# Laying the first steps of the FFN layers among the second attention's last tile

## The chip, the cores and the metric

The kernel runs on the 8 cores of one Trainium2 chip. There is no exchange between the cores: each computes its share of the rows alone. The metric is device microseconds of the slowest core, so a gain counts only if the core that ends last has it.

## What is computed

Four sequences of 1024 tokens and 128 channels go through two layers.

```
x  = x + attention0(norm(x)) + quantized_linear(norm(x))
xn = norm(x)
x  = x + attention1(xn) + ffn_layers(xn)
```

`attention1` is a linear attention with 16 heads of 64: a running state per head, a gate, an RMS norm of each head's output, a product with `Wo`. `ffn_layers` is a stack of 6 layers, each of a local attention (window 32, 16 heads of 64, l2-normed and rotated queries and keys) and a gated feed-forward block. What matters for the change: `attention1` and `ffn_layers` both start from `xn`, and neither reads the other's result. They meet only in the last sum.

## The kernel before

**Cores and parts.** Two cores share a sequence. Even cores run the first part (`PLANS[0]`, `plan.first == 0`: tiles 0 to 4 of 128 tokens), odd cores the second part (`PLANS[1]`: tiles 5 to 7, with more work on earlier tiles for the state and the windows). The program of each engine is written out by hand in order, one branch for each part, and semaphores join the engines.

**Phases.** `l0_phase` is the first layer. `l1_attn_phase` is the second attention, one tile after another (`outs` tiles in a part). `l1_ffn_phase` is the 6 layers: a list of steps, one for each layer and tile (30 in the first part, 27 in the second). `store_phase` adds and stores.

**The last tile of the second attention.** TensorE runs the outputs of the tile (`output(c)`, with the products `out(c)` of the tile before between them). VectorE multiplies them with a gate (`o1`, L1342), ScalarE squares, VectorE gates, sums, takes reciprocal roots in a dozen small operations and scales (`og`, L1356). TensorE transposes the result (`turn_o`, L1086), ScalarE keeps it (`oT`, L981), TensorE multiplies with `Wo` (`out`, L1138, 8 products), and VectorE adds to the residual (`add_y`, L1296). That sets `y_kept`.

**The steps of the FFN layers.** They are pipelined by hand. The loop `for n in range(-4, N + 6)` calls `first_part(n)` or `second_part(n)`, which lays pieces of steps n-3 to n+2 among each other. For step 0 the pieces are:

- in iteration -2: query and key projections (`project`, L1744); VectorE's rotary tables (L1978), then the rotation out of PSUM (L1988, L1989), the sums of squares (L2005) and the begin of the reciprocal roots (`roots_floor`, L2022, to `rsqrt_guess`, L134);
- in iteration -1: GpSimd ends the roots (`refine`, L1512 to L1522) and adds the rotated halves (L1497); VectorE scales (`scale_q`, L2037, `scale_k`, L2042); TensorE transposes (`turn_q`, `turn_k`), and the scores follow (L1786), with the same pieces of step 1's begin; in the second part also the maxima, the exponentials and `turn_p(0, 0)` (L1799);
- in iteration 0: the values (L1815) from `V2`, which SP fills by 10 copies for each step (L1472) out of `V`; VectorE divides (L2073).

Zeroes are set once: GpSimd clears pieces of `V` and `kT` at the start (L1481 to L1487), VectorE the other half of `kT` (L1970), and GpSimd's `clear_v2` four pieces of `V2` at the end of iteration -1 (L1531).

**Where they meet.** In each engine's program the second attention stands first, then the layers. ScalarE, TensorE, VectorE and GpSimd wait for the last `y_kept` before anything of the layers, as the layers' buffers and PSUM banks lie on those of the second attention. SP loads the second layer's weights before that and copies as soon as `V` is there.

Of the kernel before, what the change touches and what calls it, by code (L numbers as in the profile page):

```python
# [16 lines left out]
F32 = mybir.dt.float32  # L17
BF16 = mybir.dt.bfloat16
# [47 lines left out]
class Plan:  # L66
# [815 lines left out]
def l1_attn_phase(nc, io, keep):  # L882
# [3 lines left out]
    with ExitStack() as ctx:  # L886
# [5 lines left out]
        nw = keep["nw"]  # L892
        qs, ks, vs = sb("qs1", [P, INNER]), sb("ks1", [P, INNER]), sb("vs1", [P, INNER])
        fs, twoG = sb("fs1", [P, INNER]), sb("gs1", [P, 2, INNER])
        sqa, sqb, sqo = (sb(n, [P, INNER]) for n in ("sqa1", "sqb1", "sqo1"))
        bt, bv = sb("bt1", [P, NT, HEADS]), sb("bv1", [P, NT, HEADS])
# [3 lines left out]
        qT, kT, qdT = sb("qT1", [P, NCH, P]), sb("kT1", [P, NCH, P]), sb("qdT1", [P, NCH, P])  # L900
        vp, kp = sb("vp1", [P, INNER]), sb("kp1", [P, INNER])
        Wd = sb("Wd1", [P, 2, NCH, P])

        St, StA = sb("St", [P, NCH, P]), sb("StA", [P, NCH, D1])
        diagonal = [(slice(a * D1, a * D1 + D1), St[a * D1:a * D1 + D1, :, a * D1:a * D1 + D1]) for a in range(2)]
        zeros = sb("zeros1", [1, 512], BF16)
# [3 lines left out]

        PA, PB = ps("PA1", [P, 2, 512]), ps("PB1", [P, 2, 512])
# [55 lines left out]
        def l1_act(act, plan):  # L967
            l0_act = keep["l0_act"]
            def follow(plan):
# [91 lines left out]

            follow(plan)

        def l1_pe(pe, plan):
# [4 lines left out]
            def follow(plan):  # L1069
# [135 lines left out]
                for m in range(outs):  # L1205
                    n, ahead = none + m, m + 1 < outs
                    pe.wait_ge(s["k_kept"], 2 * n + 2)
                    if shift + m > 0:

                        pe.wait_ge(s["st_kept"], shift + m)  # L1210
                    turn(PC, qs, "q_turned")
                    pe.wait_ge(s["b_kept"], 1)
                    if m > 1:
                        pe.wait_ge(s["y_kept"], m - 1)
                    turn(PD, ks, "k_turned")
                    if ahead:
                        project_q(m + 1)
                    if m > 0:
                        turn_o(m - 1)
                    scores(m)  # L1220
                    if ahead:
                        project_k(m + 1)
                    if m > 0:
                        pe.wait_ge(s["oT_kept"], m)
                    pe.wait_ge(s["vp_ready"], n + 1)
                    if m == 0:
                        pe.wait_ge(s["b_kept"], 2)
                    for c in range(NCH):
# [17 lines left out]
        def l1_dve(dve, plan):  # L1246
# [3 lines left out]
            def follow(plan):  # L1250
# [72 lines left out]
                for m in range(outs):  # L1323
# [32 lines left out]
                    dve.tensor_tensor(heads(og[:]), heads(og[:]), wide(ro[:]), ALU.mult).then_inc(s["o2_ready"], 1)  # L1356
                add_y(outs - 1)
# [6 lines left out]
def l1_ffn_phase(nc, io, keep):  # L1364
# [7 lines left out]
    with ExitStack() as ctx:  # L1372
# [3 lines left out]

        tab = {k: sb("t_" + k, [P, OWN, D1]) for k in rot}
        qc, kc = sb("qc", [P, INNER]), sb("kc", [P, INNER])
        t2q, t2k = sb("t2q", [P, INNER]), sb("t2k", [P, INNER])
        sqa, sqb = sb("sqa", [P, INNER]), sb("sqb", [P, INNER])  # L1380

# [3 lines left out]
        qT = sb("qT", [P, NCH, P])  # L1385

        kT = sb("kT", [P, 2, NCH, WINDOW + OWN * P])
        V = sb("V", [P, 2, 2, NCH, D1])

        V2 = sb("V2", [P, 2, WINS, 2, NCH, D1])  # L1390
        mx, den, rden = (sb(n, [P, HEADS]) for n in ("mx", "den", "rden"))
        E = sb("E", [P, INNER])
        TP = sb("TP", [P, NCH, P])
        on, oT = sb("on", [P, INNER]), sb("oT", [P, NCH, P])
# [4 lines left out]
        PS, PR = ps("PS", [P, 2, 512]), ps("PR", [P, 2, 512])  # L1399
        PO, PT1, PM, PF = ps("PO", [P, 512]), ps("PT1", [P, 512]), ps("PM", [P, 512]), ps("PF", [P, 512])  # L1400
# [43 lines left out]
        def ffn_sp(sp, plan):  # L1444
            def follow(plan):
# [118 lines left out]
        def ffn_act(act, plan):  # L1564
            act.wait_ge(consts, FFN_IN)

            def follow(plan):
                steps, N, real, whole, i = view(plan)
                at = counting(plan)
                act.wait_ge(l1["y_kept"], len(plan.outs))  # L1570
# [141 lines left out]
                for n in range(-4, N + 6):  # L1712
                    (second_part if plan.first else first_part)(n)

            follow(plan)

        def ffn_pe(pe, plan):
            pe.wait_ge(consts, FFN_IN)

            def follow(plan):  # L1720
                steps, N, real, whole, i = view(plan)
                at = counting(plan)
                pe.wait_ge(l1["y_kept"], len(plan.outs))
                pe.wait_ge(l1["o1_ready"], len(plan.outs))
                pe.wait_ge(l0["xa_set"], 2 * OWN)
# [68 lines left out]
                def turn_p(n, g):  # L1794
                    pe.wait_ge(*at("exp_done", i[n], g))
# [162 lines left out]
                for n in range(-4, N + 6):  # L1958
                    (second_part if plan.first else first_part)(n)

            follow(plan)

        def ffn_dve(dve, plan):
            dve.wait_ge(consts, FFN_IN)

            def follow(plan):
                steps, N, real, whole, i = view(plan)
                at = counting(plan)
                dve.wait_ge(l1["y_kept"], len(plan.outs))
                dve.memset(kT[0:D1, 1], 0.0).then_inc(s["zeroed_too"], 1)  # L1970
                ch = Chain(dve, s["v_chain"])

                def tables(n):
# [5 lines left out]
                    ch.after()  # L1979

# [166 lines left out]
                def second_part(n):  # L2147
# [48 lines left out]
                for n in range(-4, N + 6):  # L2196
                    (second_part if plan.first else first_part)(n)

            follow(plan)
# [4 lines left out]
def store_phase(nc, io, keep):  # L2204
    ident, X, XA, f = keep["ident"], keep["X"], keep["XA"], keep["ffn"]
    with ExitStack() as ctx:
        sem = lambda n: ctx.enter_context(nc.semaphore(n))
        turned = ctx.enter_context(nc.psum_tensor("turned", [P, 2, 2, 512], F32))
# [43 lines left out]
def build(nc, io):  # L2252
    with ExitStack() as ctx:
# [32 lines left out]
        with ExitStack() as inner:  # L2286
            early = lambda n, s, d=F32: inner.enter_context(nc.sbuf_tensor(n, s, d))
            keep["XN"] = early("XN", [P, NT, P])
            keep["W5"], keep["wb"], keep["wo1"] = early("W5", [P, 5, INNER]), early("wb", [P, HEADS]), early("wo1", [P, NCH, C])
# [32 lines left out]
        def _(act):  # L2322
            def program(plan):
                l0["act"](act, plan)
                l1["act"](act, plan)
                ffn["act"](act, plan)
# [14 lines left out]
        def _(dve):  # L2341
            def program(plan):
                l0["dve"](dve, plan)
                l1["dve"](dve, plan)
                ffn["dve"](dve, plan)
# [88 lines left out]
```

## Time and profile before

| | us |
|---|---|
| median of 3 runs | 1035.65 (1034.83 to 1036.93) |
| the profiled execution | 1037.05 |
| its span, slowest core (core 7) | 1035.2 |
| spans of even cores (first part) | 1028.3 to 1032.3 |
| spans of odd cores (second part) | 1028.2 to 1035.2 |
| busy, core 7: TensorE, VectorE, ScalarE, GpSimd | 840.2, 842.9, 611.0, 359.6 |

The span runs from the first to the last instruction of a core; what lies around it was 1.85 us in the profiled execution. VectorE and TensorE are the fullest, each at 81% of the span, an average over all stages; the change touches a stretch of some 70 us, from 405 us on in core 7.

### The profile page before, as it was taken

What the parts mean: (1) busy time and instruction counts of PE and PEld (TensorE: products, weight loads), DVE (VectorE), ACT (ScalarE), POOL (GpSimd) and SP (SyncE); (2) the same over time, 40 slices, a digit from 0 to 9 for tenths busy, and PEclk for the clock granted to TensorE, in tenths of its full rate; (3) what the DMA queues carried; (4) which work ended last, traced back from release to release, by engine and by line L of the source; (5) the groups of instructions that cost most, each with busy time, mean ns of one, the idle gap of its engine ahead of it and who ended that gap; (6) DMA issues with size and microseconds to landing.
All of it is one profiled execution on the core that took longest, in us unless ns stands there. A gap on an engine that the chain in (4) does not pass through costs nothing.

```text
span 1035.2 us, 24868 instructions; the slowest of 8 cores (1028.2 to 1035.2 us)
## 1 busy us (share of the span) xinstructions
PE 840.2 (81%) x9828; PEld 564.2 (55%) x9828; DVE 842.9 (81%) x1791; ACT 611.0 (59%) x1118; POOL 359.6 (35%) x610
## 2 busy tenths in 40 slices
PE   1578877777888888468989998778899899989984
PEld 0224655555664566335656666555666566656663
DVE  3898898988727687568999998788999999989962
ACT  1575767777874653034666666556566666657651
POOL 6248830000003321263434443343444344434420
PEclk9999999999999999678999999999999999999995
DMA  5500000000000000111221153024213511522110
GB/s 160 168 0 1 2 3 3 3 2 2 3 2 1 2 1 31 71 41 42 64 61 42 42 149 77 2 87 118 62 42 106 120 42 42 149 64 55 42 43 8
DMA packets 35242, 50.63 MB, mean 49 GB/s; under 512 B 6960, under 2 KB 19502, under 8 KB 34350
## 3 DMA queue, kind: packets, MB, share of 16 engines
q1 hardware_dynamic: 28358, 38.46, 14.5%
q10 hardware_dynamic: 6760, 10.48, 3.2%
q8 instruction: 81, 1.33, 0.6%
q14 instruction: 43, 0.35, 0.1%
HBM read 21.45 MB, written 0.20 MB: 21 GB/s over the span
## 4 chain that ended last, share of the span: by engine, by line
DVE 44%; PE 26%; issue 11%; ACT 9%; POOL 7%; SPq 1%; DMA 1%; DVEq 0%; POOLq 0%; ACTq 0%
DVE mxh L802 7%; PE pO L626 4%; PE pS L601 3%; DVE ss L2005 3%; DVE qc L1988 3%; ACT sqb L1578 3%; DVE kc L2042 3%; ACT sqa L1578 3%; PE PF L1859 3%; DVE qc L2037 2%; DVE H L2087 2%; DVE t2k L1989 2%; PE PR L1744 2%; DVE XA L2097 2%; DVE kc L1988 2%
## 5 line engine op out<-in xcount | busy, mean ns | idle before, releaser
L1744 PE MATMUL PR<-Wqkv,XA 128*128 128x512 f32 x320 | 177.6, 639 | 39.1 <-ACT sqa L1578 21.0
L802 DVE TENSOR_REDUCE mxh<-pS 128x1 f32<-128x512 f32 x256 | 159.2, 683 | 18.0 <-PE pS L601 17.0
L508 ACT ACTIVATE PT<-pE 128x512 f32<-128x512 f32 x256 | 135.5, 607 | 35.6 <-PE pE L614 34.4
L1497 POOL TENSOR_TENSOR qc<-qc,t2q 128x512 f32<-128x512 f32 x52 | 65.1, 1273 | 172.2 <-DVE t2q L1989 172.1
L1497 POOL TENSOR_TENSOR kc<-kc,t2k 128x512 f32<-128x512 f32 x54 | 91.6, 1717 | 71.1 <-DVE t2k L1989 71.1
L614 PE MATMUL pE<-qTe,kT 64*128 64x128 bf16 x1024 | 83.7, 224 | 7.6 <-ACT PT L508 7.1
L1744 PEld LDWEIGHTS PR<-Wqkv,XA 128*128 128x128 f32 x320 | 50.6, 199 | 58.3 <-issue 54.3
L1598 ACT ACTIVATE qT<-PS 128x512 f32<-128x512 f32 x52 | 31.1, 598 | 74.0 <-PE PS L1760 74.0
L626 PE MATMUL pO<-PT,Vaug 128*9 128x128 f32 x2048 | 69.3, 278 | 0.0
L1608 ACT ACTIVATE kT<-PS 64x512 f32<-64x512 f32 x108 | 63.9, 592 | 7.4 <-PE PS L1760 4.6
L614 PEld LDWEIGHTS pE<-qTe,kT 64*128 64x128 bf16 x1024 | 57.2, 97 | 15.0 <-ACT PT L508 12.3
L405 POOL COPY XA<-XN 64x128 f32<-64x128 f32 x10 | 2.9, 287 | 172.3 <-ACT XN L497 172.0
L601 PE MATMUL pS<-kT,qTm 64*128 64x512 bf16 x128 | 48.4, 440 | 17.1 <-DVE mxh L802 16.0
L601 PE MATMUL pS<-kT,Ktok 64*128 64x512 bf16 x128 | 45.0, 420 | 18.2 <-DVE mxh L802 18.1
L1815 PE MATMUL PO<-V,TP 128*32 128x128 f32 x1664 | 57.1, 278 | 2.2 <-issue 1.5
L1618 ACT ACTIVATE E<-E 128x512 f32<-128x512 f32 x52 | 32.9, 632 | 41.4 <-DVE E L2058 41.4
L1786 PE MATMUL PS<-kT,qT 128*32 128x128 f32 x1664 | 56.2, 276 | 0.0
L1786 PEld LDWEIGHTS PS<-kT,qT 128*32 128x32 f32 x1664 | 42.2, 109 | 24.7 <-issue 24.7
L626 PEld LDWEIGHTS pO<-PT,Vaug 128*9 128x9 f32 x2048 | 50.6, 92 | 8.0 <-issue 1.7
L1826 PE MATMUL PM<-oT,Wo 128*128 128x128 f32 x416 | 53.3, 281 | 1.5 <-DVE xm L2018 0.8
L1826 PEld LDWEIGHTS PM<-oT,Wo 128*128 128x128 f32 x416 | 48.4, 191 | 6.7 <-issue 4.8
L1841 PEld LDWEIGHTS PF<-xnT,W 128*128 128x128 f32 (+1 forms) x312 | 39.8, 185 | 22.1 <-ACT G L1634 15.2
(300 smaller groups left out, 2038.6 us busy)
## 6 DMA issues: line engine op xcount, KB each, us to landing
V<-V SPq DMA_DIRECT2D x156, 128.0 KB, 2.4
V<-V SPq DMA_DIRECT2D x104, 64.0 KB, 2.1
Wqkv<-in_L_ffn_Wqkv ACTq DMA_DIRECT2D x4, 1536.0 KB, 7.1
Wqkv<-in_L_ffn_Wqkv SPq DMA_DIRECT2D x2, 1536.0 KB, 7.4
Wo<-in_L_ffn_Wo ACTq DMA_DIRECT2D x4, 512.0 KB, 10.3
W<-in_L_ffn_W ACTq DMA_DIRECT2D x4, 341.0 KB
Wo<-in_L_ffn_Wo SPq DMA_DIRECT2D x2, 512.0 KB, 8.7
W<-in_L_ffn_W SPq DMA_DIRECT2D x2, 341.0 KB
```

The source lines that it names most:

```text
L508: act.activation(PT[:, (n * HEADS + h) % RING, 4 * part:4 * part + 4], pE[:, e % BANKS], ACT.Exp, scale=SCALE0).then_inc(s["exp_done"], 1)
L601: pe.matmul(pS[:, j % BANKS, :], twoQ[n % 2][r, h // 2, :], kT[r, h // 2, a * 512:a * 512 + 512], start=True, stop=True).then_inc(s["s_rea ...
L614: mm = pe.matmul(pE[:, e % BANKS, j % 4, :], kT[r, h // 2, j * P:j * P + P], qTe[r, h // 2, :], start=True, stop=True)
L626: mm = pe.matmul(pO[r:r + D0 + 1, q, :], Vaug[:, j, h, :], PT[:, (n * HEADS + h) % RING, j, :], start=(j == 0), stop=(j == NT - 1), skip_g ...
L802: dve.tensor_reduce(mxh[:, h, a:a + 1], pS[:, j % BANKS, :], AX_X, ALU.max).then_inc(s["max_done"], 1)
L1497: ins = pool.tensor_tensor(dst, dst, halves(t2[:])[:, :, e, :], ALU.add)
L1578: act.activation(bank(dst, h), PR[:, h, :], ACT.Square).then_inc(s[done], 1)
L1608: ins = act.activation(kT[r, a, 4 * h:4 * h + 4, WINDOW + P * u:WINDOW + P * u + P], chunks(PS[r, h, :]), ACT.Copy)
L1744: pe.matmul(PR[:, h, :], tile(XA, n), Wqkv[:, l % 2, c:c + 512], start=True, stop=True)\
L1786: mm = pe.matmul(PS[r:r + WINDOW, g, (c % 4) * P:(c % 4) * P + P], qT[:, c, r:r + WINDOW], kT[:, :, c, k:k + D1], start=False, stop=(c % 4 ...
L1815: mm = pe.matmul(PO[r:r + WINDOW, (c % 4) * P:(c % 4) * P + P], TP[:, c, r:r + WINDOW], V2[:, i[n] % 2, w, :, c, :], start=True, stop=True ...
L1826: mm = pe.matmul(yA, Wo[:, steps[n][0] % 2, c, :], oT[:, c, :], start=(c == 0), stop=(c == NCH - 1))
```

## The change

`Plan` gets a number `joint`, -1 in the first part and 0 in the second. The engine programs of the layers no longer run by themselves but hand back a function `layers(first, last)`, and the second attention calls it: iterations -4 to -2 among its last tile in both parts, and in the second part iteration -1 as well. The rest follows after the second attention. In detail:

- VectorE runs iterations -4 to -2 ahead of the last tile's `o1`; TensorE runs them after the tile's outputs, ahead of the last `turn_o`; ScalarE ahead of the squares of `o1`.
- Iteration -1 of the second part ("scores too") stands on TensorE between the last `turn_o` and the last `out`, on ScalarE behind `oT`, on VectorE ahead of the last `add_y`.
- Waits: GpSimd's first clears wait for what the last tile has read, no more for `y_kept`. `clear_v2`, SP's first copies to `V2` and TensorE's rest (`layers(plan.joint)`) now wait for `y_kept`; `turn_p(0, .)` waits for `oT`.
- VectorE's clear of `kT` moves behind the tables. VectorE's wait for the roots at the end of an iteration of the second part stays only where a norm of x needs it.
- The buffers are laid out anew in SBUF and PSUM, so that those of the early steps lie in memory and banks that are free by then. No shape changes.

```
+        self.joint = 0 if first else -1
...
 # l1_act, in the loop over tiles
+                    if m + 1 == outs:
+                        layers(-4, -1)
                     act.wait_ge(s["o1_ready"], m + 1)
                     act.activation(sqo[:], o1[:], ACT.Square).then_inc(s["sqo"], 1)
...
                 keep_turned(outs - 1, oT, PA, "o_turned", "oT_kept")
+                layers(-1, plan.joint)
...
 # l1_pe, behind the loop over tiles
+                pe.wait_ge(s["g_kept"], 2 * outs)
+                layers(-4, -1)
                 turn_o(outs - 1)
+                layers(-1, plan.joint)
                 pe.wait_ge(s["oT_kept"], outs)
                 for c in range(NCH):
                     out(c)
...
 # l1_dve, in the loop over tiles
                         sums(n + 1)
                         norms(n + 1)
+                    else:
+                        layers(-4, -1)
                     dve.wait_ge(s["o_ready"], m + 1)
...
+                layers(-1, plan.joint)
                 add_y(outs - 1)
...
 # ffn_sp
                     if n == 0:
                         sp.wait_ge(s["zeroed"], 1)
+                        sp.wait_ge(l1["y_kept"], len(plan.outs))
...
 # ffn_pool
-                pool.wait_ge(l1["y_kept"], len(plan.outs))
+                pool.wait_ge(l1["w_ready"], 2 * len(plan.outs))
+                pool.wait_ge(l1["g_ready"], 2 * len(plan.outs))
+                pool.wait_ge(l1["gw_ready"], len(plan.outs))
                 pool.memset(V[P - WINDOW:P, 1], 0.0).then_inc(s["zeroed"], 1)
...
 # clear_v2
                     pool.wait_ge(s["k_summed"], 1)
+                    pool.wait_ge(l1["y_kept"], len(plan.outs))
                     for b in range(2):
...
 # ffn_act
-                act.wait_ge(l1["y_kept"], len(plan.outs))
...
 # ffn_pe
-                pe.wait_ge(l1["y_kept"], len(plan.outs))
-                pe.wait_ge(l1["o1_ready"], len(plan.outs))
-                pe.wait_ge(l0["xa_set"], 2 * OWN)
...
                 def turn_p(n, g):
+                    if n == 0:
+                        pe.wait_ge(l1["oT_kept"], len(plan.outs))
...
-                for n in range(-4, N + 6):
-                    (second_part if plan.first else first_part)(n)
-
-            follow(plan)
+                def layers(first, last=N + 6):
+                    if first == -4:
+                        pe.wait_ge(l0["xa_set"], 2 * OWN)
+                    if last > first == plan.joint:
+                        pe.wait_ge(l1["y_kept"], len(plan.outs))
+                    for n in range(first, last):
+                        (second_part if plan.first else first_part)(n)
+
+                return layers
+
+            return follow(plan)
...
 # ffn_dve
-                dve.wait_ge(l1["y_kept"], len(plan.outs))
-                dve.memset(kT[0:D1, 1], 0.0).then_inc(s["zeroed_too"], 1)
...
                     ch.after()
+                    if n == 0:
+                        dve.memset(kT[0:D1, 1], 0.0).then_inc(s["zeroed_too"], 1)
...
-                    if real(n + 2) or whole(n - 1):
+                    if whole(n - 1):
                         roots_done(n + 2 + 1)
-                    if whole(n - 1):
                         normalize_x(n - 1)
...
 # build, the same for each engine but SP and GpSimd
-                l1["pe"](pe, plan)
-                ffn["pe"](pe, plan)
+                layers = ffn["pe"](pe, plan)
+                l1["pe"](pe, plan, layers)
+                layers(plan.joint)
                 store["pe"](pe, plan)
```

## Rows read from the trace of the kernel before

**Rows 1.** Cores view: span and mean granted TensorE clock, two cores.
```profile
...
core 6: 1032.3 us, clock 0.959
core 7: 1035.2 us, clock 0.958
```

**Rows 2.** Stage view, core 7: busy us per engine, granted clock, DMA share, GB/s.
```profile
...
431.00:451.00 20.00, 8.55 (x10) 2.54 (x10) 13.49 (x19) 2.82 (x5) 11.07 (x16) 0.67 0.00 0
...
570.00:590.00 20.00, 18.39 (x209) 12.58 (x208) 18.46 (x36) 13.55 (x24) 8.16 (x14) 1.00 0.21 53
```

**Rows 3.** VectorE timeline, core 7: start, us, operation, [idle before <-releaser].
```profile
...
416.55 1.22 DVE L1342 TENSOR_TENSOR o<-PA,fs 128x1024 f32<-128x1024 f32 x1 [5.98 <-PE PA L1107]
...
422.56 1.22 DVE L1356 TENSOR_TENSOR og<-og,ro 128x1024 f32<-128x1024 f32 x1
...
432.28 4.54 DVE L1970 MEMSET kT<- 64x5376 f32 x1 [1.25 <-issue]
...
438.39 0.69 DVE L1988 TENSOR_TENSOR qc<-PR,t_cos_q 128x512 f32<-128x512 f32 x1
...
446.83 0.18 DVE L134 TENSOR_SCALAR rr<-rr 128x32 int32<-128x32 int32 x1
450.38 0.69 DVE L1988 TENSOR_TENSOR kc<-PR,t_cos_k 128x512 f32<-128x512 f32 x1 [3.37 <-POOLq L1522]
...
456.53 0.69 DVE L1988 TENSOR_TENSOR qc<-PR,t_cos_q 128x512 f32<-128x512 f32 x1
...
464.00 1.27 DVE L2022 TENSOR_SCALAR ss<-ss 128x32 f32<-128x32 f32 x1
...
473.11 2.02 DVE L2037 TENSOR_TENSOR qc<-qc,rr 128x1024 f32<-128x1024 f32 x1
...
477.91 0.69 DVE L1988 TENSOR_TENSOR qc<-PR,t_cos_q 128x512 f32<-128x512 f32 x1 [0.55 <-PE PR L1744]
```

**Rows 4.** TensorE timeline, core 7, same columns.
```profile
...
423.84 1.97 PE L1086 MATMUL PA<-ident,og 128*128 128x128 f32 x8 [7.12 <-DVE og L1356]
426.92 3.79 PE L1138 MATMUL PD<-wo,oT 128*128 128x128 f32 x16 [1.11 <-ACT oT L981]
...
451.81 2.05 PE L1744 MATMUL PR<-Wqkv,XA 128*128 128x512 f32 x2 [5.28 <-DVE t2k L1989]
...
467.74 1.12 PE L1799 MATMUL PT<-ident,E 128*128 128x128 f32 x4 [3.61 <-ACT E L1618]
...
470.49 1.94 PE L1815 MATMUL PO<-V,TP 128*32 128x128 f32 x32
...
485.93 2.05 PE L1826 MATMUL PM<-oT,Wo 128*128 128x128 f32 x16
...
488.54 1.02 PE L1744 MATMUL PR<-Wqkv,XA 128*128 128x512 f32 x2
```

**Rows 5.** GpSimd timeline, core 7, same columns.
```profile
...
455.29 7.37 POOL L1531 MEMSET V<- 64x2048 f32 x4
462.75 2.49 POOL L1497 TENSOR_TENSOR qc<-qc,t2q 128x512 f32<-128x512 f32 x2
```

**Rows 6.** SP's queue, core 7, same columns.
```profile
454.59 6.22 SPq L1472 DMA_DIRECT2D V<-V  x10
```

**Rows 7.** DMA issues of the page: count, KB each, median us to landing.
```profile
V<-V SPq DMA_DIRECT2D x156, 128.0 KB, 2.4
```

**Rows 8.** Two-microsecond windows, core 7, columns as rows 2.
```profile
...
465.00:467.00 2.00, 0.00 (x0) 0.00 (x0) 1.90 (x6) 0.00 (x0) 1.19 (x5) 0.95 0.00 0
467.00:469.00 2.00, 1.26 (x5) 1.25 (x6) 1.90 (x4) 1.26 (x3) 1.50 (x6) 0.50 0.00 0
```

**Rows 9.** VectorE timeline, core 0 (first part), columns as rows 3.
```profile
...
352.94 1.23 DVE L1342 TENSOR_TENSOR o<-PA,fs 128x1024 f32<-128x1024 f32 x1 [6.16 <-PE PA L1107]
...
367.13 0.29 DVE L1296 TENSOR_TENSOR X<-PD,X 128x128 f32<-128x128 f32 x1 [6.96 <-PE PD L1138]
...
388.75 1.23 DVE L2042 TENSOR_TENSOR kc<-kc,rr 128x1024 f32<-128x1024 f32 x1 [3.37 <-POOLq L1522]
```

More of the change, by code:

```diff
@@ L892, in l1_attn_phase @@
         nw = keep["nw"]
+        sqa, sqb = (sb(n, [P, INNER]) for n in ("sqa1", "sqb1"))
         qs, ks, vs = sb("qs1", [P, INNER]), sb("ks1", [P, INNER]), sb("vs1", [P, INNER])
+        kp = sb("kp1", [P, INNER])
+        qT, kT = sb("qT1", [P, NCH, P]), sb("kT1", [P, NCH, P])
+        bt, bv = sb("bt1", [P, NT, HEADS]), sb("bv1", [P, NT, HEADS])
+        StA, zeros = sb("StA", [P, NCH, D1]), sb("zeros1", [1, 512], BF16)
         fs, twoG = sb("fs1", [P, INNER]), sb("gs1", [P, 2, INNER])
-        sqa, sqb, sqo = (sb(n, [P, INNER]) for n in ("sqa1", "sqb1", "sqo1"))
-        bt, bv = sb("bt1", [P, NT, HEADS]), sb("bv1", [P, NT, HEADS])
+        sqo = sb("sqo1", [P, INNER])
         so, ro = sb("so1", [P, HEADS]), sb("ro1", [P, HEADS])
@@ L965, in l1_pool, with l1_act @@
             follow(plan)
-        def l1_act(act, plan):
+        def l1_act(act, plan, layers):
             l0_act = keep["l0_act"]
@@ L1060, in follow, with l1_pe @@
                 keep_turned(outs - 1, oT, PA, "o_turned", "oT_kept")
+                layers(-1, plan.joint)
             follow(plan)
-        def l1_pe(pe, plan):
+        def l1_pe(pe, plan, layers):
             l0_pe = keep["l0_pe"]
@@ L1244, in l1_pe, with l1_dve @@
             follow(plan)
-        def l1_dve(dve, plan):
+        def l1_dve(dve, plan, layers):
             l0_dve = keep["l0_dve"]
@@ L1375, in l1_ffn_phase @@
         ps = lambda n, s, d=F32: ctx.enter_context(nc.psum_tensor(n, s, d))
+        on = sb("on", [P, INNER])
         tab = {k: sb("t_" + k, [P, OWN, D1]) for k in rot}
-        qc, kc = sb("qc", [P, INNER]), sb("kc", [P, INNER])
-        t2q, t2k = sb("t2q", [P, INNER]), sb("t2k", [P, INNER])
-        sqa, sqb = sb("sqa", [P, INNER]), sb("sqb", [P, INNER])
+        qc, kc, t2q = sb("qc", [P, INNER]), sb("kc", [P, INNER]), sb("t2q", [P, INNER])
         NSS = 2 * HEADS + 1
@@ L1384, in l1_ffn_phase @@
         tp = sb("tp", [P, NSS])
-        qT = sb("qT", [P, NCH, P])
+        mx, den, rden = (sb(n, [P, HEADS]) for n in ("mx", "den", "rden"))
         kT = sb("kT", [P, 2, NCH, WINDOW + OWN * P])
-        V = sb("V", [P, 2, 2, NCH, D1])
         V2 = sb("V2", [P, 2, WINS, 2, NCH, D1])
[L1391 to L1394, printed above, removed]
+        oT = sb("oT", [P, NCH, P])
         st, mv = sb("st", [P, 6]), sb("mv", [P, 2])
@@ L1397, in l1_ffn_phase @@
         G, H = sb("G", [P, 3, P]), sb("H", [P, 3, P])
-        PS, PR = ps("PS", [P, 2, 512]), ps("PR", [P, 2, 512])
-        PO, PT1, PM, PF = ps("PO", [P, 512]), ps("PT1", [P, 512]), ps("PM", [P, 512]), ps("PF", [P, 512])
+        sb("gap", [P, keep["l1_end"] - nc.sbuf_base], mybir.dt.uint8)
+        t2k = sb("t2k", [P, INNER])
+        sqa, sqb = sb("sqa", [P, INNER]), sb("sqb", [P, INNER])
+        qT = sb("qT", [P, NCH, P])
+        V = sb("V", [P, 2, 2, NCH, D1])
+        E = sb("E", [P, INNER])
+        TP = sb("TP", [P, NCH, P])
+        PO, PT1 = ps("PO", [P, 512]), ps("PT1", [P, 512])
+        PR, PS = ps("PR", [P, 2, 512]), ps("PS", [P, 2, 512])
+        PM, PF = ps("PM", [P, 512]), ps("PF", [P, 512])
         heads = lambda t: t.rearrange("p (h d) -> p h d", d=D1)
@@ L1956, in second_part, with layers @@
                         project_v(n + 2, 0)
-                for n in range(-4, N + 6):
-                    (second_part if plan.first else first_part)(n)
-            follow(plan)
+                def layers(first, last=N + 6):
+                    if first == -4:
+                        pe.wait_ge(l0["xa_set"], 2 * OWN)
+                    if last > first == plan.joint:
+                        pe.wait_ge(l1["y_kept"], len(plan.outs))
+                    for n in range(first, last):
+                        (second_part if plan.first else first_part)(n)
+                return layers
+            return follow(plan)
         def ffn_dve(dve, plan):
@@ L2194, in second_part, with layers @@
                         invert(n + 1)
-                for n in range(-4, N + 6):
-                    (second_part if plan.first else first_part)(n)
-            follow(plan)
+                def layers(first, last=N + 6):
+                    if first == -4:
+                        dve.wait_ge(l1["g_ready"], 2 * len(plan.outs))
+                    for n in range(first, last):
+                        (second_part if plan.first else first_part)(n)
+                return layers
+            return follow(plan)
         return {"sp": ffn_sp, "pool": ffn_pool, "act": ffn_act, "pe": ffn_pe, "dve": ffn_dve}
@@ L2207, in store_phase @@
         sem = lambda n: ctx.enter_context(nc.semaphore(n))
+        ctx.enter_context(nc.psum_tensor("other", [P, 2, 512], F32))
         turned = ctx.enter_context(nc.psum_tensor("turned", [P, 2, 2, 512], F32))
@@ L2287, in build @@
             early = lambda n, s, d=F32: inner.enter_context(nc.sbuf_tensor(n, s, d))
-            keep["XN"] = early("XN", [P, NT, P])
-            keep["W5"], keep["wb"], keep["wo1"] = early("W5", [P, 5, INNER]), early("wb", [P, HEADS]), early("wo1", [P, NCH, C])
+            keep["wo1"] = early("wo1", [P, NCH, C])
+            keep["XN"], keep["W5"], keep["wb"] = early("XN", [P, NT, P]), early("W5", [P, 5, INNER]), early("wb", [P, HEADS])
             keep["brow"] = early("brow1", [BROWS, 2, INNER // BROWS])
@@ L2324, in program @@
                 l0["act"](act, plan)
-                l1["act"](act, plan)
-                ffn["act"](act, plan)
+                layers = ffn["act"](act, plan)
+                l1["act"](act, plan, layers)
+                layers(plan.joint)
             by_plan(act, keep, program)
@@ L2333, in program @@
                 l0["pe"](pe, plan)
-                l1["pe"](pe, plan)
-                ffn["pe"](pe, plan)
+                layers = ffn["pe"](pe, plan)
+                l1["pe"](pe, plan, layers)
+                layers(plan.joint)
                 store["pe"](pe, plan)
@@ L2343, in program @@
                 l0["dve"](dve, plan)
-                l1["dve"](dve, plan)
-                ffn["dve"](dve, plan)
+                layers = ffn["dve"](dve, plan)
+                l1["dve"](dve, plan, layers)
+                layers(plan.joint)
                 store["dve"](dve, plan)
```

7 lines of the change are left out of this document (3 added, 4 removed).

## The prediction

> **What bounds the kernel now.** I read the spans first, then the busy time by stage, then each engine's timeline about the joint of the two phases. The spans say which part counts: the slowest core is an odd one, second part, 2.9 us behind the slowest even core [rows 1]. A gain in the first part alone would not move the metric, so the sum is made for core 7. The stages show two regimes. Deep in the layers VectorE is busy for 18.5 of 20 us and TensorE runs at its full clock of 2.4 GHz; at the joint VectorE has 13.5 of 20, TensorE 8.6 at a mean granted clock of 0.67 [rows 2]. So the joint is a chain in which each engine waits for another, and what is cut out of it comes off the end, since the steady steps behind it follow from it one by one.
>
> In the VectorE timeline the reader should see that chain. It idles 5.98 us until the last outputs are there (`o1` at 416.55), works on the norm until 423.78, and waits through transposes, copy and `out` for the last add. Only then the layers begin: a clear of `kT` (4.54 us, from 432.28), tables, the rotations of step 0 from 438.39, the roots begun by 447.01, then 3.37 us idle behind GpSimd's refinement until 450.38 [rows 3]. Neither phase reads the other's result, so all this waiting is only for buffers.
>
> **Second part, step by step (core 7).** Times are those of the span before.
>
> *Tables and clear.* From the clear to the first rotation VectorE took 438.39 - 432.28 = 6.1 us. Moved ahead of `o1` they fit the 5.98 us of idle before 416.55, so they cost nothing; without that cover they cost the 6.1. GpSimd's first clears move to the same place, off the path. The first projection starts when TensorE has the outputs done, about 416.55, and takes 1.02 [rows 4], so the first rotation is at 417.6.
>
> *Iteration -2.* VectorE's work from the first rotation to the begun roots took 447.01 - 438.39 = 8.62 us, with its waits for projections and squares [rows 3]. It now stands ahead of `o1`: 417.6 + 8.62 = 426.2. This is a delay for the second attention's tail, of 9.7 us, and behind `o1` on VectorE everything of the tail waits. `o1` to `og` took 7.23 us: 433.45. Meanwhile GpSimd's refinement (3.37 us) is done, so its stall is hidden. The next piece, the rotation of step 0's second key half, stood at 450.38: 16.9 us ahead.
>
> *Iteration -1.* TensorE now has the transposes of `og` first, 1.97 us [rows 4], where before it could begin step 0's value projection at once. From that projection (451.81) to the first rotation of step 1 (456.53) were 4.72 us, so that rotation is at 433.5 + 1.97 + 4.72 = 440.2, that is 16.3 ahead. From there to `turn_p(0, 0)` (467.74) were 11.21 us. One small VectorE operation in it took 1.27 us beside GpSimd's addition from 462.75, where the same kind of operation before it, with no such neighbour, leaves 0.18 [rows 3, 5]; GpSimd will stand still there, so I take 1.09 off: `turn_p(0, 0)` at 440.2 + 10.1 = 450.3.
>
> *The last `out`.* TensorE now runs `turn_p`, one projection and the 8 products of `out` before it may set `y_kept`. At 2.4 GHz the same pieces in another order (8 products of `output`, `turn_p`, projection) took 489.56 - 485.93 = 3.63 us. At 1.2 GHz `turn_p` and projection took 470.49 - 467.74 = 2.75 and `out` 3.79, together 6.54 [rows 4]. Which one? Before, TensorE idled 3.61 us ahead of `turn_p` and its granted clock fell from 0.95 to 0.50 just in the window where it resumed [rows 4, 8]. Now the idle is shorter by the 1.09 us, 2.5 us, and the clock had fallen only near the end of the 3.6. I take the full clock: `y_ready` at 453.95, and with the add of 0.29 [rows 9] and a handshake `y_kept` at 454.3. The page "TensorE: Matmul & The Clock Gate" of the Trainium skill (Part 1: The HAM clock gate) says that the throttled state is the default and activity releases it; that speaks for the slower figure here, and by it the sum below would be smaller by 2.9 us.
>
> *The new wait.* `y_kept` now stands ahead of three things: GpSimd's `clear_v2`, SP's copies and TensorE's step 0. On GpSimd, queued behind the four clears, are the additions of step 1's queries, the refinement of step 1's roots and the additions of its keys; VectorE waits for the second of these before it scales step 1's queries, and all of step 1 hangs on that. The clears took 7.37 us and the additions 2.49 [rows 5], the refinement 3.37. Before, they ran while VectorE and TensorE were at iteration -1; now they are bare: 454.3 + 7.37 + 0.09 + 2.49 + 3.37 + 0.1 = 467.7. The other two are covered by this: 10 copies took 6.22 us to issue and 2.4 to land [rows 6, 7], so the values start by 463.1 and end 1.94 later [rows 4], and with its division of 0.7 VectorE is free at 465.8, 1.9 us ahead of GpSimd. If the copies took 1.9 us more they would bind instead.
>
> *Sum.* The scaling of step 1's queries stood at 473.11 [rows 3]. It moves to 467.7: **5.4 us** of the 16.3 are left. Behind it I see nothing that differs: the same neighbours on GpSimd and TensorE as before up to the first rotation of step 2 (477.91), and steady steps after that.
>
> *Edits at nothing.* New places in SBUF and PSUM change no shape. The dropped wait of VectorE for roots only moves that wait to the next iteration, where step 1's scaling (above) needs it. The wait of `turn_p(0, .)` for `oT` is met some 14 us earlier, as ScalarE copies at 435.5.
>
> **First part.** On core 0 the step's pieces delay `o1` (352.94) by about the same 9.7 us, and `y_kept` from 367.42 to 377.1 [rows 9]. Iteration -1 follows there and VectorE scales step 0's keys at once instead of at 388.75; TensorE first needs its two value projections, up to 2.05 each at the lower clock [rows 4], so about 9 us are gained. Nothing stands bare behind `y_kept`: the clears stay in iteration -1, behind it in both kernels. The slowest even core would end at 1032.3 - 9 = 1023, core 7 at 1035.2 - 5.4 = 1029.8; the second part still sets the time.
>
> **Forecast.** 1035.65 - 5.4 = 1030.2 us for the median. The profiled execution took 1037.05 for a span of 1035.2, 1.4 above the median; by it the changed kernel has 1031.65.
>
> **Bounds of the terms.** Projections and transposes of iteration -1 may already run at 2.4 GHz. The string of 4.72 us then shrinks to where step 0's keys are scaled, some 1.3 us less; a little better waiting in iteration -2 gives up to 0.5. That makes 7.2 us, 1028.5. At the other end everything of `out` at 1.2 GHz leaves 2.5 us, 1033.1, and another half microsecond of waits in iteration -2 1033.6.
>
> **Rivals.**
>
> *A: TensorE is at 1.2 GHz for `turn_p` and `out`.* 6.54 instead of 3.63 us, 2.5 us gained: 1033.1. For it: the clock of 0.50 in the same place before. Against: the shorter idle. Chance 0.22.
>
> *B: the gain goes to the first part alone.* If the two clears of `kT`, which ran side by side before (no row shows either alone), come one after the other and delay the first rotation by the whole 4.54 less the slack of about 1, 3.6 us, and `out` falls to 1.2 GHz with that longer gap, the second part keeps nothing: 1034 to 1036 while the even cores gain 9. Also the case that the chain's end was not what set the slowest core. Chance 0.10.
>
> *C: slower, GpSimd's queue.* Place: what stands behind `y_kept` on GpSimd. Price: one for one; it decides when that string takes over 13.3 + 5.4 = 18.7 us. Clears and copies now start together and go to the same buffer; were the clears to take double, 14.7 us, the time would be 1037.7. Against: before, the copies (from 454.59, 6.22 long) and the clears (from 455.29) overlapped just as much, at 7.37. Chance 0.08.
>
> *D: more than forecast.* The string on GpSimd is shorter or TensorE faster, 1027 to 1028.5. The whole 16.3 us can't come out, since the waits for `y_kept` are in the code. Chance 0.08.
>
> **Numbers.** My forecast, 1028.5 to 1031.8, has 0.52. Range 1028.4 to 1034: it leaves out C, most of B and D. A change under 0.2%, 2.1 us, can hardly be told from none here. Faster: the forecast, D and nearly all of A, 0.80. Same: B and the rest of A, 0.12. Slower: C, 0.08.
>
> **What would show it.** In the changed profile of an odd core: (1) tables and the clear of `kT` before the last `o1`; (2) `o1` 9 to 10 us later, about 426; (3) no idle of 3.4 us behind GpSimd's refinement of step 0; (4) the last `out` after `turn_p`, in 2 us and not 3.8; (5) the four clears of `V2` directly behind the last add, about 454, and VectorE idle for 2 us or more until step 1's roots come; (6) step 1's query scaling 5 us earlier. On even cores the layers' first key scaling 9 to 11 us earlier. The prediction is wrong if (5) is not where VectorE waits longest, if the copies end last, or if the steady steps take another time than before.

## The result and the profile after

The changed kernel takes 1031.85 us, the median of 9 runs; the kernel before took 1037.92 in 9 runs beside it. The ratio is 0.9942 [0.9925, 0.9958], which is 6.0 us or 0.6% less. The forecast was 5.4 us less. Two of the 9 runs, 1040.50 and 1079.11 us, were in a slow state with a lower granted clock on half of the cores, and the ratio leaves them out.

The cores view of the changed kernel, span and mean granted clock, shows who sets the time now:

```profile
...
core 5: 1028.7 us, clock 0.963
core 6: 1017.0 us, clock 0.967
core 7: 1024.8 us, clock 0.958
```

The even cores lie between 1017.0 and 1019.4 us, the odd ones between 1024.2 and 1028.7. The gap between the two parts has grown from 2.9 us [rows 1] to 9.3, so the first part gained more, and the metric got only what the second part gained.

**A ruler for the rest.** Spans can't be compared core by core: core 7's fell by 10.4 us, but 6.0 of these arose ahead of the place of the change. The VectorE timeline of the kernel before, core 7, has the end of the last product with the decay (`Wd`), the last thing VectorE does ahead of the stretch that was changed:

```profile
...
409.88 0.68 DVE L1333 TENSOR_TENSOR Wd<-PD,Wqkv 128x512 f32<-128x512 f32 x1
```

That is 410.56. From here to the scaling of step 1's queries, the end of the sum in the prediction, it took 473.11 - 410.56 = 62.55 us [rows 3]. From that scaling to the end of the span every odd core of every kernel below takes 560.8 to 564.6 us and every even core 613.2 to 615.6. The mean of the four odd cores was 562.0 before and 563.0 after, and 561.8 to 564.3 over all kernels: what the joint saves arrives at the end to within some 2.5 us. So the distance "`Wd` to step 1" is the ruler. Its mean over four cores:

| us from the last `Wd` to the scaling of step 1's queries | odd cores | even cores |
|---|---|---|
| before | 62.2 | 69.3 |
| after | 56.7 | 57.6 |
| difference | -5.5 | -11.7 |

**The second part after, core 7.** VectorE timeline: start, us, operation, [idle before <-releaser].

```profile
...
403.86 0.68 DVE L1346 TENSOR_TENSOR Wd<-PD,Wqkv 128x512 f32<-128x512 f32 x1
...
407.32 4.54 DVE L2012 MEMSET kT<- 64x5376 f32 x1 [1.18 <-issue]
411.78 0.62 DVE L2021 TENSOR_TENSOR qc<-PR,t_cos_q 128x512 f32<-128x512 f32 x1
...
419.63 1.22 DVE L1357 TENSOR_TENSOR o<-PA,fs 128x1024 f32<-128x1024 f32 x1
...
426.84 0.68 DVE L2021 TENSOR_TENSOR kc<-PR,t_cos_k 128x512 f32<-128x512 f32 x1
...
431.63 1.22 DVE L2075 TENSOR_TENSOR kc<-kc,rr 128x1024 f32<-128x1024 f32 x1 [2.38 <-POOL kc L1521]
432.78 0.68 DVE L2021 TENSOR_TENSOR qc<-PR,t_cos_q 128x512 f32<-128x512 f32 x1
...
440.24 0.18 DVE L2055 TENSOR_SCALAR ss<-ss 128x32 f32<-128x32 f32 x1
...
448.01 0.29 DVE L1309 TENSOR_TENSOR X<-PD,X 128x128 f32<-128x128 f32 x1 [2.85 <-PE PD L1147]
...
458.63 0.69 DVE L2106 TENSOR_TENSOR on<-PO,rden 128x512 f32<-128x512 f32 x1 [9.13 <-PE PO L1841]
461.62 1.22 DVE L2070 TENSOR_TENSOR qc<-qc,rr 128x1024 f32<-128x1024 f32 x1 [2.30 <-POOLq L1546]
```

The reader should see three things. The idle 5.98 us ahead of `o1` and 3.37 us ahead of the key rotation [rows 3] are gone: tables and clear stand where the first was, iteration -2 follows ahead of `o1`, and between 411.78 and 426.84 VectorE waits once, for about a microsecond. Iteration -1 ends with the last add at 448.01. And then VectorE stands still, but for one division, for 9.13 us and again for 2.30: that is the new wait, bare, with nothing to do beside it. The 9.13 are for step 0's values, for which TensorE itself waits 8.73 us for SP's copies (below); the 2.30 are for GpSimd, whose timeline shows what it does in this stretch.

```profile
...
428.26 3.34 POOL L1521 TENSOR_TENSOR kc<-kc,t2k 128x512 f32<-128x512 f32 x2 [4.30 <-DVE t2k L2022]
448.45 7.37 POOL L1556 MEMSET V<- 64x2048 f32 x4 [16.85 <-DVE X L1309]
455.90 2.48 POOL L1521 TENSOR_TENSOR qc<-qc,t2q 128x512 f32<-128x512 f32 x2
...
461.28 0.25 POOL L1545 TENSOR_TENSOR rr<-tp,rr 128x32 f32<-128x32 f32 x1
```

SP's queue there, from 446 to 460 us:

```profile
448.38 6.21 SPq L1493 DMA_DIRECT2D V<-V  x10
```

GpSimd idles 16.85 us for the last add, then clears, adds step 1's queries and ends its roots without a pause until 461.53. The clears and additions are as long as before [rows 5]; they have only lost their cover.

TensorE, same core and columns:

```profile
...
426.98 1.97 PE L1095 MATMUL PA<-ident,og 128*128 128x128 f32 x8 [8.52 <-DVE og L1371]
...
442.97 0.63 PE L1825 MATMUL PT<-ident,E 128*128 128x128 f32 x4 [2.60 <-ACT E L1642]
443.44 1.78 PE L1768 MATMUL PR<-Wqkv,XA 128*128 128x512 f32 x2
445.02 2.89 PE L1147 MATMUL PD<-wo,oT 128*128 128x128 f32 x16
456.63 1.94 PE L1841 MATMUL PO<-V,TP 128*32 128x128 f32 x32 [8.73 <-DMA V<-V]
```

In windows of core 7 (us, busy us of TensorE, weight loads, VectorE, ScalarE, GpSimd, granted clock, DMA share, GB/s) the wait shows as a hole: of the 14 us from 448 VectorE works 2.56, while the steady stretch looks like the one before [rows 2]. The two-microsecond windows show the clock.

```profile
448.00:462.00 14.00, 5.37 (x70) 3.57 (x70) 2.56 (x5) 1.68 (x3) 12.30 (x17) 0.63 0.29 76
564.00:584.00 20.00, 18.39 (x208) 12.73 (x209) 18.45 (x37) 13.32 (x24) 7.79 (x14) 1.00 0.25 61
443.00:445.00 2.00, 2.00 (x6) 0.99 (x7) 1.86 (x4) 1.12 (x2) 0.00 (x0) 0.64 0.00 0
445.00:447.00 2.00, 2.00 (x11) 1.98 (x10) 0.16 (x1) 0.00 (x0) 0.00 (x0) 0.51 0.00 0
447.00:449.00 2.00, 0.91 (x8) 0.71 (x7) 0.99 (x3) 0.00 (x0) 0.55 (x1) 1.00 0.00 0
```

**The first part after, core 0.** VectorE timeline; the last `Wd` ends at 346.97.

```profile
...
377.51 0.29 DVE L1309 TENSOR_TENSOR X<-PD,X 128x128 f32<-128x128 f32 x1 [6.96 <-PE PD L1147]
377.72 1.21 DVE L2075 TENSOR_TENSOR kc<-kc,rr 128x1024 f32<-128x1024 f32 x1
```

Step 0's keys are scaled right behind the last add, 30.75 us after `Wd`; before it was 41.97 [rows 9], 11.2 more.

### The profile page after: what moved, and what is told of

Read it like the earlier page. It is cut to its first block, busy times and chain, and to the rows that moved or that the text cites. A ratio compares the mean times of both kernels' runs of the same rounds, so it can differ in the third digit from the quotient of the medians.

```text
span 1028.7 us, 24869 instructions; the slowest of 8 cores (1017.0 to 1028.7 us)
## 1 busy us (share of the span) xinstructions
PE 837.0 (81%) x9828; PEld 563.3 (55%) x9828; DVE 840.4 (82%) x1791; ACT 609.9 (59%) x1118; POOL 362.1 (35%) x610
## 4 chain that ended last, share of the span: by engine, by line
DVE 45%; PE 25%; issue 11%; ACT 9%; POOL 9%; DMA 1%; SPq 1%; DVEq 0%; POOLq 0%; ACTq 0%
DVE mxh L804 7%; PE pO L628 4%; PE pS L603 3%; DVE ss L2038 3%; DVE qc L2021 3%; ACT sqb L1602 3%; DVE kc L2075 3%; ACT sqa L1602 3%; PE PF L1885 3%; DVE qc L2070 2%; DVE H L2120 2%; PE PB L1088 2%; DVE XA L2130 2%; DVE t2k L2022 2%; PE pE L616 2%
## 5 line engine op out<-in xcount | busy, mean ns | idle before, releaser
L1768 PE MATMUL PR<-Wqkv,XA 128*128 128x512 f32 x320 | 173.4, 625 | 30.3 <-ACT sqa L1602 17.0
L1841 PE MATMUL PO<-V,TP 128*32 128x128 f32 x1664 | 57.1, 278 | 10.8 <-DMA V<-V 8.7
L1841 PEld LDWEIGHTS PO<-V,TP 128*32 128x32 f32 x1664 | 43.2, 110 | 21.7 <-issue 19.3
```

What stands on the lines that cost most here:

```text
L1768: pe.matmul(PR[:, h, :], tile(XA, n), Wqkv[:, l % 2, c:c + 512], start=True, stop=True)\
L1841: mm = pe.matmul(PO[r:r + WINDOW, (c % 4) * P:(c % 4) * P + P], TP[:, c, r:r + WINDOW], V2[:, i[n] % 2, w, :, c, :], start=True, stop=True ...
```

## Experiments

The kernels of experiments 1 to 4 are the changed kernel with one edit each; 5 builds on 1, and 6 on 5. The edits are shown with cuts. "Odd" and "even" are the ruler, mean of four cores.

**1. Is the wait for `y_kept` what eats the gain?** `V2` lies on buffers of the second attention (`fs1`, `gs1`, `sqo1`, `ro1`, `qdT1`, `vp1`, `Wd1` and some small ones). The last to be read is `ro1`, when `og` is scaled (L1371), which sets `o2_ready`; `oT1`, which `out` still reads, lies beyond them. So the clears and copies can be released some 21 us sooner.

```
 # ffn_sp, ahead of step 0's copies
-                        sp.wait_ge(l1["y_kept"], len(plan.outs))
+                        sp.wait_ge(l1["o2_ready"], len(plan.outs))
 # clear_v2
-                    pool.wait_ge(l1["y_kept"], len(plan.outs))
+                    pool.wait_ge(l1["o2_ready"], len(plan.outs))
```

> The changed kernel, but the clears of V2 on GpSimd and SP's first copies into it wait for o2_ready (the last scaling of og) and no more for y_kept; nothing that the last products read lies under V2. Theory (the clears, with the additions and the refinement queued behind them on GpSimd, are bare behind y_kept and eat 11 of 16 us): on odd cores step 1's query scaling comes about 10.5 us earlier, 46.5 us after the last product with the decay (57.1 in the changed kernel), now bound by y_kept, the values and their division. Even cores stay as they are (1017 to 1019 us) and then set the time: about 15 us under the kernel before, ratio 0.985. Rival (what waits for y_kept is hidden anyway, and TensorE's turn_p and out at the lower clock are what is left): less than 1 us against the changed kernel, ratio 0.994.

Measured: 1022.93 us, 0.9857 [0.9833, 0.988] of the kernel before; odd 46.7, even 57.5. GpSimd of core 7 (its last `Wd` ends at 407.46):

```profile
...
434.73 7.37 POOL L1556 MEMSET V<- 64x2048 f32 x4 [0.21 <-POOL kc L1521]
442.19 2.48 POOL L1521 TENSOR_TENSOR qc<-qc,t2q 128x512 f32<-128x512 f32 x2
```

VectorE of the same core:

```profile
...
443.54 1.17 DVE L132 TENSOR_SCALAR rr<-ss 128x32 int32<-128x32 int32 x1
...
452.05 0.29 DVE L1309 TENSOR_TENSOR X<-PD,X 128x128 f32<-128x128 f32 x1 [2.81 <-PE PD L1147]
...
454.15 1.88 DVE L2070 TENSOR_TENSOR qc<-qc,rr 128x1024 f32<-128x1024 f32 x1
```

The clears stand directly behind the key additions, under cover, and from the last add to the scaling are 2.1 us instead of 13.6. The odd cores gain another 10.0 us. The chip gains 8.9 (1031.85 - 1022.93). On the odd cores the rest of the span was 1.3 us longer than in the changed kernel (564.3 against 563.0 in the mean, cause not known), and the even cores are now as late as the odd: spans of 1018.2 to 1020.2 against 1018.1 to 1020.9.

**2. Which half of the wait, clears or copies?** The same edit for GpSimd alone:

> The changed kernel with only the clears of V2 released by o2_ready; the copies still wait for y_kept. Theory: GpSimd ends last in the changed kernel, the copies 2.3 us before it (VectorE waited that long after its division). So on odd cores the scaling of step 1's queries comes 2.3 us earlier and waits for the copies and the values: 54.8 us after the last product with the decay instead of 57.1. Ratio to the kernel before 0.992. Rival (the copies end last): no change, 57.1, ratio 0.994. Rival (y_kept costs nothing): no change.

Measured: 1030.8 us, 0.9921 [0.9891, 0.9951]; odd 55.7. VectorE of core 7 (last `Wd` ends at 410.23):

```profile
...
446.31 1.18 DVE L132 TENSOR_SCALAR rr<-ss 128x32 int32<-128x32 int32 x1
...
454.87 0.29 DVE L1309 TENSOR_TENSOR X<-PD,X 128x128 f32<-128x128 f32 x1 [2.85 <-PE PD L1147]
465.49 0.69 DVE L2106 TENSOR_TENSOR on<-PO,rden 128x512 f32<-128x512 f32 x1 [9.14 <-PE PO L1841]
466.10 1.21 DVE L2070 TENSOR_TENSOR qc<-qc,rr 128x1024 f32<-128x1024 f32 x1
```

From the last add's end to the scaling are 10.9 us instead of 13.3: now the copies end last, 2.4 us sooner than GpSimd's string did, which is the margin of 2.30 in the changed kernel. But the ruler gave 0.9 more than expected. The last add itself is 1.2 later: the small operation that took 0.18 in the changed kernel takes 1.18 again, beside GpSimd's addition (444.96, 2.49 long), which is back at its old place. The expectation had left that out.

The same edit for SP alone:

> The changed kernel with only the copies into V2 released by o2_ready; the clears still wait for y_kept. Theory: GpSimd's queue decides, so nothing changes: step 1's query scaling at 57.1 us after the last product with the decay, ratio 0.994. Rival (the copies end last): the whole 10 us come here, ratio 0.985.

Measured: 1031.51 us, 0.9941 [0.9917, 0.9965]; odd 57.1, the same as three of the four odd cores of the changed kernel. So the copies hide behind the clears, and the two must be released together.

**3. Was it worth laying iteration -1 ahead of the last output?** `joint` is set to -1 in the second part too; the waits for `y_kept` stay.

```
-        self.joint = 0 if first else -1
+        self.joint = -1
```

> The changed kernel with joint = -1 in the second part too: iteration -1 (the scores) comes after y_kept again, only iteration -2 stays among the last tile. Theory: the early scores put 16 us of work in front of y_kept and so in front of the clears; without them y_kept comes about 29.6 us after the last product with the decay, the clears run beside iteration -1 as in the kernel before, and step 1's query scaling stands 22.7 us after that, at 52.4 instead of 57.1: odd cores 4.7 us earlier than in the changed kernel, ratio 0.990. Rival (the scores ahead of the output are what gives the odd cores their gain): odd cores 5 us or more later than in the changed kernel, ratio 0.999 or above.

Measured: 1027.89 us, 0.9903 [0.9876, 0.993]; odd 51.6, even 57.3. VectorE of core 7 (last `Wd` ends at 406.34):

```profile
...
435.60 0.29 DVE L1309 TENSOR_TENSOR X<-PD,X 128x128 f32<-128x128 f32 x1 [6.88 <-PE PD L1147]
...
456.96 0.69 DVE L2106 TENSOR_TENSOR on<-PO,rden 128x512 f32<-128x512 f32 x1 [0.36 <-PE PO L1841]
457.57 1.52 DVE L2070 TENSOR_TENSOR qc<-qc,rr 128x1024 f32<-128x1024 f32 x1
```

The old wait for the last outputs is back (6.88 us idle ahead of the add), but the add is 14 us sooner after `Wd`, and clears and copies run under iteration -1: the scaling follows the division at once. So the part of the change that puts the scores ahead of the output costs the second part 5.1 us by the ruler, with the waits where they are. With the waits of experiment 1 it gains 4.9 (46.7 against 51.6), if these waits would give `joint` at -1 nothing. That kernel was not run, but in this trace the clears (from 440.78) follow the key additions after 0.21 us and the values (at 455.81) start without idle, so neither waits for `y_kept`. By the chip's time the two intervals just overlap, 0.9903 [0.9876, 0.993] against 0.9942 [0.9925, 0.9958].

**4. The dropped wait for the roots.** The prediction costed it at nothing. It is put back at the end of iteration -2 alone, ahead of `o1`.

```
-                    if whole(n - 1):
+                    if n == -2 or whole(n - 1):
                         roots_done(n + 2 + 1)
+                    if whole(n - 1):
                         normalize_x(n - 1)
```

> The changed kernel with VectorE's wait for the refined roots back at the end of iteration -2 of the second part (only there). Theory (the 3.4 us behind GpSimd's refinement of step 0 were bare before and are now hidden beside the norm of the last tile): the wait is bare again, ahead of o1, and everything behind it comes 3.4 us later: step 1's query scaling at 60.5 us after the last product with the decay on odd cores instead of 57.1, ratio to the kernel before 0.9975. Rival (that stall was no part of the gain, as the chain behind it waits for GpSimd anyway): 57.1, ratio 0.994.

Measured: 1036.04 us, 0.998 [0.996, 1.0]; odd 60.5. The `o1` of core 7:

```profile
...
424.00 1.23 DVE L1357 TENSOR_TENSOR o<-PA,fs 128x1024 f32<-128x1024 f32 x1 [3.37 <-POOLq L1546]
```

All 3.37 us of GpSimd's refinement come back, and the ruler moves by 3.8 of the 5.5 us gained (by 3.4 against cores 1, 3 and 7 of the changed kernel; its core 5 was ahead of them for another reason, see below). Leaving the wait out isn't free of effect: it is what lets iteration -2 stand ahead of `o1` without this stall. By the order of the code, which no run tried, the wait can't stand behind iteration -1 at all, since the refinement is queued behind `clear_v2`, that behind the last add, and the add behind this wait on VectorE.

**5. The last output ahead of `turn_p`.** On top of experiment 1, TensorE runs the 8 products of `out` in iteration -1 between the scores and `turn_p(0, 0)`, in the pause in which it waits for the exponentials.

```
                     if whole(n):
                         output(n)
+                    if n == -1:
+                        keep["last_out"]()
                     if whole(n + 1):
                         turn_p(n + 1, 0)
```

> The version that releases V2 by o2_ready, and in the second part TensorE runs the last 8 products ahead of turn_p, while it waits for the exponentials. Theory: with GpSimd out of the way, y_kept and the values behind it end last on odd cores; the products fit the 2.6 us of idle, y_kept comes 2.5 us earlier, and step 1's query scaling 2.3 us: 44.4 us after the last product with the decay instead of 46.7. Even cores unchanged at 57.5, so they set the time (1018 to 1020 us): ratio 0.985, within 0.001 of the version without it. Rival (on odd cores GpSimd still ends last): 46.7.

Measured: 1020.81 us, 0.9845 [0.9812, 0.9878]; odd 44.0, even 57.2. TensorE of core 7 (last `Wd` ends at 411.26):

```profile
...
447.07 2.05 PE L1147 MATMUL PD<-wo,oT 128*128 128x128 f32 x16
450.91 0.63 PE L1831 MATMUL PT<-ident,E 128*128 128x128 f32 x4 [1.79 <-ACT E L1648]
453.48 1.08 PE L1847 MATMUL PO<-V,TP 128*32 128x128 f32 x32 [1.08 <-DVE X L1315]
```

`out` takes 2.05 us on all of its 16 instructions, where the changed kernel took 2.89, and is off the path: VectorE reaches the last add (453.13) without idle. The odd cores gain 2.7 us, but the time of the chip is not told apart from experiment 1's (0.9845 against 0.9857): the even cores, with 1017.4 to 1018.8, are in the way.

**6. Both parts.** So the first part gets the same: `joint` is 0 there as well, `add_y` stands ahead of iteration -1's first `add_up` and `clear_v2` ahead of the additions of step 1's queries.

```
-        self.joint = 0 if first else -1
+        self.joint = 0
...
 # ffn_dve and ffn_pool, first_part
+                    if n == -1:
+                        keep["last_y"]()
                     if whole(n + 1):
                         add_up(n + 1, 0)
...
+                    if n == -1:
+                        clear_v2()
                     if whole(n + 2):
                         add_q(n + 2, 0)
-                    if n == -1:
-                        clear_v2()
```

> As the version before, and the first part too runs iteration -1 ahead of its last add (joint = 0; VectorE adds ahead of the sums of the exponentials, TensorE runs the last products behind the scores), with GpSimd's clears of V2 ahead of step 1's query additions. Theory: on even cores iteration -1 begins behind og and no more behind y_kept (5 us less with TensorE's transposes of og in the way), and the values no longer wait for the clears (3.4 us): step 1's query scaling at 50.5 us after the last product with the decay instead of 57.5, give or take 1.5. Odd cores as in the version before, 44.4. Slowest core 1015 to 1018, ratio 0.983. Rival (the even cores lose at another place what they gain, or the clock of TensorE takes it): even cores over 55, ratio 0.985.

Measured: 1017.95 us, 0.9823 [0.9794, 0.9851]: the lowest median of all, 18.6 us less than the kernel before, which took 1036.51 in runs beside it. The interval overlaps experiment 5's; the ruler tells the two apart. Odd 43.9, even 51.4. VectorE of core 0 (last `Wd` ends at 345.35):

```profile
...
368.86 1.22 DVE L2085 TENSOR_TENSOR kc<-kc,rr 128x1024 f32<-128x1024 f32 x1
...
388.58 0.28 DVE L1315 TENSOR_TENSOR X<-PD,X 128x128 f32<-128x128 f32 x1
...
397.15 1.22 DVE L2080 TENSOR_TENSOR qc<-qc,rr 128x1024 f32<-128x1024 f32 x1
```

The keys of step 0 no longer wait for the last add: they are scaled 23.5 us after `Wd` instead of 30.75, and step 1 keeps 6.2 of these 7.2. What is bare there now is `turn_p`, which waits 3.92 us for the last add. The spans are 1009.5 to 1016.0.

## Why the prediction came out as it did

The amount was right (5.4 us forecast, 5.5 by the ruler, 6.0 by the medians), and so was the cause of the lost 11 us. Three of its steps were off: `turn_o`, `out` and the first part. On core 7 the first made `turn_p` 1.3 us early, together with a shorter iteration -2, and the second made the end of `out` 1.3 us later; that these cancelled so closely is luck. All on core 7, counted from the end of `Wd` in each kernel (410.56 and 404.54):

| step | predicted | measured |
|---|---|---|
| first rotation | 7.0 | 7.2 |
| `o1` | 15.6 (9.7 later) | 15.1 (9.1 later) |
| rotation of step 1 | 29.6 | 28.2 |
| `turn_p(0, 0)` | 39.7 | 38.4 |
| from `turn_p` to the end of `out` | 3.6 | 4.9 |
| `y_kept` | 43.7 | 43.8 |
| from `y_kept` to the scaling | 13.4 | 13.3 |

- **Tables, clear, iteration -2: right.** They fit the idle time ahead of `o1`; from the first rotation to `o1` it took 7.85 us, 0.8 less than the 8.62 taken, with better waiting. The lengthy case of rival B, clears of `kT` one after the other, did not come: VectorE's (from 407.32, 4.54 long) and GpSimd's (from 405.60, 4.58) still ran side by side.
- **`turn_o` in the way, 1.97 us: wrong.** The prediction put the transposes of `og` ahead of the string from step 0's value projection to the rotation of step 1. The measured string goes elsewhere: key rotation at 426.84, GpSimd's addition (3.34), key scaling after 2.38 idle for it, rotation at 432.78. That is 5.9 us, against 456.53 - 450.38 = 6.15 before [rows 3]. TensorE's transposes run beside it and cost nothing. This made the rotation of step 1 some 0.8 us earlier than forecast, on top of the shorter iteration -2.
- **The 1.09 us of the small operation: right.** With GpSimd standing still it took 0.18 (440.24); in experiments 1 and 2 a neighbour of it in the same chain took 1.17 and 1.18 beside the addition, and TensorE's pause ahead of `turn_p` was 3.75 us instead of 2.60. In experiment 1 the operation ended at 444.71 and the addition at 444.67. The Trainium skill, "SBUF — State Buffer", section "Who interferes with whom", says that a VectorE operation such as `tensor_scalar` in its two-port mode and GpSimd lock each other out for a whole instruction; the rows agree in that the one ends with the other, but don't show the mode.
- **`out` at the full clock: wrong on three of the four odd cores.** The step said 3.63 us for `turn_p`, projection and `out`. Core 7 needed 4.94, between that and rival A's 6.54: `turn_p` ran at 2.4 GHz, then the granted clock fell to 0.64 and 0.51 and came back at 447. The prediction's reason, that a shorter pause keeps the clock, did not hold there. Cores 1 and 3 took 2.82 and 3.07 for `out` as well. Core 5 shows the other case. Its pause ahead of `turn_p` is the same 2.60 us, but its clock stays, as its windows show:

```profile
447.00:449.00 2.00, 0.13 (x1) 0.16 (x2) 1.93 (x4) 0.63 (x1) 0.00 (x0) 1.00 0.00 0
449.00:451.00 2.00, 2.00 (x14) 1.52 (x14) 1.86 (x4) 1.11 (x2) 0.00 (x0) 1.00 0.00 0
```

and its TensorE timeline:

```profile
...
448.87 0.63 PE L1825 MATMUL PT<-ident,E 128*128 128x128 f32 x4 [2.60 <-ACT E L1642]
449.33 1.02 PE L1768 MATMUL PR<-Wqkv,XA 128*128 128x512 f32 x2
450.20 1.95 PE L1147 MATMUL PD<-wo,oT 128*128 128x128 f32 x16
```

Here the three took 3.28 us, the last add was 1.5 us sooner after `Wd` (41.92 against 43.47), and the scaling too (55.5 against 57.1). So the price of the clock is 1.5 us in this place, not rival A's 2.9, and whether it is paid differs between cores of one execution. Nor did a longer pause cost more: after the 3.75 us of experiment 1, core 7 took 4.88 us for the three (from 447.06 to 451.94). The Trainium skill, "TensorE: Matmul & The Clock Gate" (Part 1: The HAM clock gate), holds that the throttled state is the default and activity releases it; three cores fell to it, one did not after the same pause.
- **The new wait: right**, in size, place and order. GpSimd's string ends last, the copies 2.3 us ahead of it (1.9 forecast). Experiments 1 to 3 show it by taking it away: both released, the odd cores gain 10.0; the clears alone 1.0; the copies alone nothing (57.1, as cores 1, 3 and 7). Rival C, clears and copies slowing each other, did not come: 7.37 and 6.21 us, as before.
- **The first part: too small**, 9 us forecast and 11.2 to 11.7 measured. The step took off two value projections, "up to 2.05 each". They run from 377.86 to 380.24, mostly beside VectorE's scaling of keys, which ends at 378.93, and the transposes of the keys start 1.15 us behind that. Against that, the transposes behind them took 1.04 us where they had taken 1.97: the granted clock was 0.82 and 1.00 from 378 to 382, and 0.50 from 389 to 393 in the kernel before. TensorE of core 0, before and after:

```profile
...
390.03 1.97 PE L1760 MATMUL PS<-ident,kc 128*128 128x128 f32 x8 [4.84 <-DVE kc L2042]
```

```profile
...
380.08 1.04 PE L1784 MATMUL PS<-ident,kc 128*128 128x128 f32 x8
```

The gain did not reach the metric, as the prediction said it would not.
- **The dropped wait at nothing: right as it stands**, but not small. Put back, it takes 3.4 to 3.8 of the 5.5 us.

## What to carry to other kernels

When work is laid ahead of a buffer's release, ask which instruction reads that buffer last, and wait for that one rather than for the end of the phase: the same move was worth 5.5 us with the late wait and 15.5 with the early one, and with the late wait less of the move (`joint` at -1) was better than more. Count what is queued behind the waiting instruction on its own engine, and release all the queues that feed one consumer together, since freeing one of two gave 0 or 1 us of 10. And look at which part of the chip ends last after each step: 11.7 us in the first part were worth nothing until the second had caught up.

## What the runs showed of the hardware

**The start of a program drifts by more than this change is worth.** The first row of the maxima of the first layer, on VectorE of core 7, in the kernel before:

```profile
...
65.38 15.04 DVE L802 TENSOR_REDUCE mxh<-pS 128x1 f32<-128x512 f32 x25
```

and in the changed kernel:

```profile
...
61.10 16.83 DVE L804 TENSOR_REDUCE mxh<-pS 128x1 f32<-128x512 f32 x28
```

4.3 us of core 7's smaller span were there before any changed code ran, and 6.0 by the end of `Wd`. Over the eight cores this first maximum started between 58.7 and 65.4 us in the kernel before and between 58.7 and 62.3 after; the end of the last `Wd` on odd cores ranged from 402.8 to 411.9 us over all nine profiles, with no relation to the edits. What causes it was not looked into. Core 5, slowest after, had `Wd` at nearly the same time in both (409.70 and 410.33), and there span and ruler agree: 6.4 us.

**The same pause, two clocks.** After equal pauses of 2.60 us, in the same code of one execution, three cores lost the 2.4 GHz within the next 4 us and one kept it. The one is the exception: in experiments 2 (copies alone) and 4 the pause was 2.60 or 2.61 us on all eight odd cores, and all eight needed 2.81 to 3.46 us for `out`, where core 5 needed 1.95. What tells them apart stays open.
